# Attention batches: segment sums gathered into three rounds of twelve tiles, and two transposes under one signal

## The edit

The eleven banks of a batch become three rounds: twelve tiles into four banks, twelve more, then eight into three. TensorE signals once per round, starts a round only when the copies of the one before are signalled, and always uses banks 4 to 7 in the same places. ScalarE copies the full banks of a round in one instruction, and the last, partly filled bank in a second one. The one-hot build and the copy wait on rounds in place of banks. The transposed weights lose their own signal: the one behind the transposed maxima stands for both. Batches, gathers, ring buffers and the arithmetic stay.

```diff
+        ROUND = 4 * PER_BANK
+        GPB = -(-BT // ROUND)
-        GPB = -(-BT // PER_BANK)
...
-        def sums_bank(k, g):
-            m = GPB * k + g // PER_BANK
-            return PS[:, 4 + m % 4, (g % PER_BANK) * SW:(g % PER_BANK + 1) * SW]
+        def sums_bank(g):
+            return PS[:, 4 + g % ROUND // PER_BANK, (g % PER_BANK) * SW:(g % PER_BANK + 1) * SW]
...
                 def take_sums(n):
-                    for g in range(0, BT, PER_BANK):
-                        m = GPB * n + g // PER_BANK
-                        width = min(PER_BANK, BT - g)
-                        act.wait_ge(s["seg_sums"], m + 1)
-                        c_.activation(out_rows[n % 2][:, g:g + width, 0:SW],
-                                      PS[:, 4 + m % 4, 0:width * SW].rearrange("p (t f) -> p t f", f=SW), ACT.Copy)\
-                          .then_inc(s["sums_taken"], 1)
+                    for g in range(0, BT, ROUND):
+                        act.wait_ge(s["seg_sums"], GPB * n + g // ROUND + 1)
+                        full = min(ROUND, BT - g) // PER_BANK
+                        rest = min(ROUND, BT - g) - PER_BANK * full
+                        last = c_.activation(out_rows[n % 2][:, g:g + PER_BANK * full, 0:SW].rearrange("p (k t) f -> p k t f", k=full),
+                                             PS[:, 4:4 + full, 0:PER_BANK * SW].rearrange("p k (t f) -> p k t f", f=SW), ACT.Copy)
+                        if rest:
+                            last.then_inc(s["sums_part"], 1)
+                            act.wait_ge(s["sums_part"], n + 1)
+                            last = c_.activation(out_rows[n % 2][:, g + PER_BANK * full:BT, 0:SW],
+                                                 PS[:, 4 + full, 0:rest * SW].rearrange("p (t f) -> p t f", f=SW), ACT.Copy)
+                        last.then_inc(s["sums_taken"], 1)
...
-                    need(act, "weights_turned", n)
+                    need(act, "tops_turned", n)
                     act.wait_ge(s["logits"], n + 1)
                     c_.activation(weight, logit, ACT.Exp).then_inc(s["weights"], 1)
-                    act.wait_ge(s["weights_turned"], n + 1)
+                    act.wait_ge(s["tops_turned"], n + 1)
...
-                    act.wait_ge(s["tops_turned"], n + 1)
...
                 for h in range(H):
-                    last = t_.transpose(PS[:, 2, h * BT:(h + 1) * BT], weight[:, h * P:(h + 1) * P], ident[0:BT, 0:BT])
-                last.then_inc(s["weights_turned"], 1)
+                    t_.transpose(PS[:, 2, h * BT:(h + 1) * BT], weight[:, h * P:(h + 1) * P], ident[0:BT, 0:BT])
...
             def segment_sums(n):
                 for g in range(BT):
-                    m = GPB * n + g // PER_BANK
-                    if g % PER_BANK == 0:
-                        need(pe, "sums_taken", m - 3)
+                    if g % ROUND == 0:
+                        need(pe, "sums_taken", GPB * n + g // ROUND)
...
-                    last = t_.matmul(sums_bank(n, g), onehot[:, g, :], ring[n % RING][:, g, 0:SW], start=True, stop=True)
-                    if g % PER_BANK == PER_BANK - 1 or g == BT - 1:
+                    last = t_.matmul(sums_bank(g), onehot[:, g, :], ring[n % RING][:, g, 0:SW], start=True, stop=True)
+                    if g % ROUND == ROUND - 1 or g == BT - 1:
                         last.then_inc(s["seg_sums"], 1)
...
             def make_hot(n, k):
                 for x in range(4):
-                    need(dve, "seg_sums", GPB * (n - 1) + (8 * x + 7) // PER_BANK + 1 if n else 0)
+                    need(dve, "seg_sums", GPB * (n - 1) + (8 * x + 7) // ROUND + 1 if n else 0)
```

More of the change, by code:

```diff
@@ L278, in gnn_kernel @@
                      "gru_gates", "gru_rz", "gru_pre", "gru_n", "gru_new", "gru_back", "gru_done", "vecg_loaded",
-                     "group_in", "dve_chain", "low_copied0", "low_copied1", "bias_clear", "no_sums_stored", "x_ready", "h_turned", "hT_ready", "xw_done",
+                     "group_in", "dve_chain", "sums_part", "low_copied0", "low_copied1", "bias_clear", "no_sums_stored", "x_ready", "h_turned", "hT_ready", "xw_done",
                      "table_ready", "table_stored", "bias_set", "first_rows", "first_stored", "rows_in_0", "rows_in_1",
                      "rows_in_2", "terms_in0", "terms_in1", "scores_turned", "scores_taken", "logits", "weights",
-                     "weights_turned", "tops_turned", "weights_in", "tops_in", "weighed", "hot_ready", "seg_sums", "sums_taken",
+                     "tops_turned", "weights_in", "tops_in", "weighed", "hot_ready", "seg_sums", "sums_taken",
                      "sums_stored0", "sums_stored1", "far_clear", "far_in0", "far_in1", "far_turned", "group_done", "far_back",
```

## The computation

```python
def _gat(x, src, dst, W, a_src, a_dst, b):
    xw = (x @ W).reshape(n, H, FH)                    # H = 4 heads, FH = 32
    al_s = jnp.einsum('nhf,hf->nh', xw, a_src)
    al_d = jnp.einsum('nhf,hf->nh', xw, a_dst)
    e = jax.nn.leaky_relu(al_s[src] + al_d[dst], NEG_SLOPE)
    m = jax.ops.segment_max(e, dst, num_segments=n)
    ee = jnp.exp(e - m[dst])
    den = jax.ops.segment_sum(ee, dst, num_segments=n)
    alpha = ee / den[dst]
    out = jax.ops.segment_sum(alpha[:, :, None] * xw[src], dst, num_segments=n)
    return out.reshape(n, H * FH) + b
```

## Where the time went without the edit

| what | value |
|---|---|
| time before, median of 3 runs | 8475.6 us (8472.11 to 8484.42) |
| profiled execution: its own time | 8466.09 us |
| profiled execution: span | 8464.2 us |
| GpSimd busy | 3436.8 us (41%) |
| TensorE matmul busy | 4614.7 us (55%) |
| VectorE busy | 3523.2 us (42%) |
| ScalarE busy | 1253.0 us (15%) |

### Its profile

How to read it: one execution, slowest core, us unless ns; L and a number is a source line. 1 busy time by engine, 2 the same in 40 slices (tenths; PEclk the granted TensorE clock), 3 DMA queues, 4 the chain that set the end, 5 groups by cost and what they waited for, 6 DMA issues and landing times.

```text
span 8464.2 us, 80629 instructions
## 1 busy us (share of the span) xinstructions
PE 4614.7 (55%) x33211; PEld 3755.4 (44%) x33212; DVE 3523.2 (42%) x3436; ACT 1253.0 (15%) x2302; POOL 3436.8 (41%) x3466
## 2 busy tenths in 40 slices
PE   6999799799699998132332333324133233233233
PEld 6999588488487444122222222223122222222222
DVE  8999710828460004233333333335133333333335
ACT  3555200000000003011111111111011111111111
POOL 1121000000000000766666666662766666666652
PEclk9999999899899999555555555556555555555556
DMA  4333444344445991234433434441244344344341
GB/s 145 126 131 131 160 180 196 127 179 166 177 194 181 201 200 26 53 97 100 105 100 101 105 99 101 105 98 44 54 106 105 95 106 105 95 105 104 96 110 42
DMA packets 991635, 1005.08 MB, mean 119 GB/s; under 512 B 461063, under 2 KB 914797, under 8 KB 975494
## 3 DMA queue, kind: packets, MB, share of 16 engines
q1 hardware_dynamic: 880278, 763.52, 29.2%
q0 software_dynamic: 111120, 238.43, 11.7%
HBM read 560.09 MB, written 341.93 MB: 107 GB/s over the span
## 4 chain that ended last, share of the span: by engine, by line
another core or an unknown queue 31%; PE 10%; issue 9%; DVE 6%; ACT 4%; SPq 1%; DMA 1%; DVEq 0%; ACTq 0%
PE PS L1208 6%; ACT arena L829 3%; SPq L467 1%; DVE arena L1772 1%; DVE arena L1781 1%; DMA arena<-segment_resets 1%; PE PS L1131 1%; PE PS L1240 0%; PE PS L1194 0%; ACT arena L839 0%; PE PS L1127 0%; DVE arena L1864 0%; DVE arena L1865 0%; PE PS L1252 0%
## 5 line engine op out<-in xcount | busy, mean ns | idle before, releaser
L698 POOL DMA_INDIRECT arena<-table,arena x3136 | 3018.2, 962 | 1427.9 <-issue 927.5
L1208 PE MATMUL PS<-arena 128*128 128x132 f32 x6272 | 1170.4, 357 | 1804.5 <-issue 1413.5
L1208 PEld LDWEIGHTS PS<-arena 128*128 128x128 f32 x6272 | 1059.0, 258 | 1931.2 <-issue 1544.2
L1772 DVE TENSOR_TENSOR arena<-PS,arena 128x1024 f32<-128x1024 f32 x392 | 470.9, 1222 | 2096.8 <-remote 1993.0
L979 PE MATMUL PS<-arena 128*128 128x256 bf16 (+1 forms) x11025 | 1190.2, 270 | 3.3 <-issue 2.7
L979 PEld LDWEIGHTS PS<-arena 128*128 128x128 bf16 x11025 | 1057.2, 98 | 126.0 <-issue 5.5
L829 ACT ACTIVATE arena<-PS 128x396 f32<-128x396 f32 (+1 forms) x1078 | 506.3, 492 | 3704.9 <-remote 2830.1
L911 PE MATMUL PS<-arena 128*128 128x49 bf16 x7936 | 804.4, 278 | 23.9 <-DVE arena L1427 21.5
L911 PEld LDWEIGHTS PS<-arena 128*128 128x128 bf16 x7936 | 776.1, 150 | 55.1 <-issue 45.1
L1194 PE MATMUL PS<-ident,arena 32*128 32x32 f32 x392 | 61.3, 293 | 1202.1 <-ACT arena L839 1190.8
L682 POOL DMA_INDIRECT segment_terms<-arena,bias_idx x98 | 101.0, 1031 | 1330.9 <-DVE arena L1717 1302.8
(11 more groups left out here) (337 smaller groups left out, 3577.7 us busy)
## 6 DMA issues: line engine op xcount, KB each, us to landing
arena<-counts SPq DMA_DIRECT2D x93, 3136.0 KB
segment_sums<-arena SPq DMA_DIRECT2D x98, 2176.0 KB
counts<-arena SPq DMA_DIRECT2D x31, 3136.0 KB, 9.4
arena<-table,arena POOLq DMA_INDIRECT x3136
table<-arena SPq DMA_DIRECT2D x2, 3332.0 KB
arena<-segment_terms SPq DMA_DIRECT2D x98, 64.0 KB
arena<-segment_resets SPq DMA_DIRECT2D x98, 64.0 KB
node_parts<-arena SPq DMA_DIRECT2D x1, 4704.0 KB, 16.9
```

Of the source, the lines that this page charges most:

```text
L698: g_.indirect_dma_start(out=ring[n % RING][:, i, :], out_offset=None, in_=table_d[j][:, :], in_offset=bass.IndirectOffsetOnAxis(ap=other[: ...
L1208: last = t_.matmul(sums_bank(n, g), onehot[:, g, :], ring[n % RING][:, g, 0:SW], start=True, stop=True)
L1772: v_.tensor_tensor(onehot[:, 8 * x:8 * x + 8, :], PS[:, 3, 0:P].unsqueeze(1).broadcast_to([P, 8, P]), places[:, t:t + 8].unsqueeze(2).broa ...
```

## On the chip

The kernel now needs 2.4% more time.

The change made the kernel slower: 8669.9 us against 8472.4 us, a ratio of 1.0238 (95% interval 1.0221 to 1.0255). The profiled execution's span went from 8464.2 to 8699.7 us, 235.5 us more; that execution of the change took 8701.5 us, 31.6 us above the median. Ratios leave out executions at a lower granted clock, here one of ten of the kernel with the merged signal alone (9558.1 us, clock 0.62 in place of 0.737).

The account below looks back on a forecast made before the run. GpSimd's gathers were taken to bound the attention batches, with 500 us of waits as the most to win (7975 us). About half of each 5 us wait, 98 times 2.3 us or 225 us, gave 8250 us, range 7990 to 8540.

Parts of the forecast that it names:

- GpSimd sets the pace, and its wait for the last signal of an earlier batch is the most that can be won: Attention batches: gathers set the pace; GpSimd waits 500 us in all, the most the change can give back (7975 us).
- A first signal that comes at once and two late ones of 5 to 9 us: A batch's segment sums: three signals left of eleven, the late two adding 10 to 18 us.
- The estimate of 25 to 33 us for a batch's sums: First matmul to GpSimd's release: 11 us arithmetic, 4 us copies, 10 to 18 us late signals, in place of 41.
- The rounds cost two copies of four banks, about 2 us each, on the path: Between rounds of sums: no overlap with copies, four banks at 0.50 us each, about 2 us, twice per batch.
- One signal for two transposes: Signals from TensorE to ScalarE: the change leaves one of two for the transposes; no separate size given.
- GpSimd's pauses let the late signals through, so count on half of the gain: GpSimd's waits per batch: about half of the 5 us won, 98 batches times 2.3 us, 225 us.
- 98 such waits: GpSimd's wait for an earlier batch's last signal, counted once per batch: 98 batches times 2.3 us gained.
- The way to the other side: Without pauses signals cost up to 16 us, missed rounds lengthen batches about 2 us: 8670 us; slower by over 0.2%, 0.22.

## Looking back

### Why the prediction was wrong

The prediction was 8250 us, faster; the kernel took 8669.9 us, slower by 2.4%. The main cause: TensorE now waits for every bank of a round to be copied before it multiplies the next, and the signal that the second round's copy hangs on comes so late that in 53 of the 92 refills of a ring buffer that must wait it falls into the pause in which GpSimd already waits for these sums. The copy (1.49 us), the third round's matmuls (3.89 us in one batch of the trace) and its signal then lengthen the pause itself: these 53 pauses last 10.0 us on average, and before the change 90 of 92 lasted 4.4 to 5.7 us. GpSimd's waits for a ring buffer grew from 500.4 to 707.2 us; with the 22.8 us more that it waits at the ends of the layers that is 229.6 of the 235.5 us by which the profiled span grew.

**GpSimd sets the pace, and its wait for the last signal of an earlier batch is the most that can be won.** Right as to the pace. Its gathers take 1.25 us each before and after, and in the kernels with all their gathers the loss goes with its waits: 506, 560, 591, 634 and 707 us at ratios of 1.0014, 1.0078, 1.0078, 1.0155 and 1.0238. That little of the wait could be won in this way is told further down.

**"A first signal that comes at once and two late ones of 5 to 9 us."** This is the step that failed. I put the delay of a signal at 5 to 9 us, which is the spacing of late signals when four banks are in flight. Measured as the copy's start less the modelled end of the last matmul, the first round's signal takes 0.3 us (median of 98 batches), but the second's 25.2 us (half of them between 10.9 and 28.4). Counted from the start of a refill, the copy of 24 tiles starts at 41.3 us in the median; with eleven signals under the same barrier, where it is the eighth bank's, at 40.7 us. Under this barrier a signal that stands for four banks arrives no sooner than the last of four, so leaving out eight of eleven bought no time. The estimate of 25 to 33 us for a batch's sums became more than 40: the last round's copy starts 46.6 us after the refill begins.

**The rounds cost two copies of four banks, about 2 us each, on the path.** The copy was put a little too long (it takes 1.49 us), and its place was not thought through. What was lost was the overlap. Before, the last bank's two tiles needed the seventh bank's copy, which had started before GpSimd's pause in 75 of 92 refills. With the barrier put alone into the kernel before, eleven signals kept, the last eight tiles need the eighth copy, in time in 43 of 92, and the kernel is 1.55% slower. With that barrier relaxed by one copy the loss is 0.78%.

**One signal for two transposes.** Alone it costs 0.14%; I gave it no price, and it needs none.

**GpSimd's pauses let the late signals through, so count on half of the gain.** The observation was borne out: without gathers for 92 of 98 batches the second round's signal took 0.03 us, a batch some 19 us and the kernel 6090.9 us. But what follows from it is the other sign. Whatever still waits when the pause begins is done one step after another inside the pause; the change put a copy, 8 tiles and a signal there. Nor was half of the wait there to be won: in the 39 refills in which the second round's copy came in time the pause still lasted 4.5 us in the median (2.9 to 5.7), since the last signal came only in the pause itself. The five of these pauses under 4 us were each followed by one of 12.6 to 17.4 us. The sum also counted 98 such waits where the trace has 92.

**The way to the other side.** The prediction named a missed round that must wait, copy and multiply while GpSimd stands, put it at 8670 us and gave being slower a chance of 0.22. That is the mechanism that was measured. That its time was met within a microsecond is luck: no row gave the 2 us per batch, which are a mean over pauses of some 10 and of some 4.5 us, and its condition, that GpSimd goes without pauses, held in none of the 92 refills. The kernel before has a wait of 16.30 us, ScalarE's for one signal while GpSimd doesn't stop, and the sum used 5 to 9 us instead.

The Trainium skill, page "TensorE: Matmul & The Clock Gate", section "The cost: per-tile semaphore tail", says that increments on matmuls serialize at about 26 ns each and that a single one on the last tile saves them. By that page the eight signals left out would save some 0.2 us a batch, an estimate. Without gathers nothing in the trace speaks against it (0.03 us from the last matmul to the copy); beside gathers the delay of one signal, 25.2 us in the median for the second round, outweighs that saving by far, and the measurement decides.

What stays open: the barrier put alone into the kernel before (1.55%) and the shared signal of the transposes alone (0.14%) make 1.69 of the 2.38%, if they add. The rest comes with fewer signals and larger copies together, and isn't divided: how much of it is the 1 us by which a four-bank copy is longer than a bank's 0.50 us wasn't tried. That fewer signals cost by getting through later is not shown: with rounds of two banks and the overlap kept (six signals, 0.78% slower) the sums came earlier than before, 33.7 in place of 44.2 us after a refill's start for 24 tiles, and the whole loss sits in the refills after a wait under 4 us. Why a long pause follows a short one isn't shown either; that the next batch's signals got too little time to come through is the likely reading. Nor is it known why, with the barrier relaxed, the seventh copy came at 38.9 us, and at 27.5 us with the full barrier.

### What to carry to other kernels

Before several signals are replaced by one, see what the finer ones let overlap: in this kernel a signal per bank with four banks in flight hid most of the late deliveries, and the barrier put them on the path. The delay of one signal isn't read from the spacing of several in flight; look for a place in the trace where one stands alone. And where an engine's pause is what ends the cycle, count what is still left to do when the pause begins: each step that moves past that point is paid in full, as the third round was here. Ask also what ends the pause: here it was a signal that came only after GpSimd had stopped, so earlier sums shortened the pause by little.

### What the runs showed of the hardware that was not expected

While GpSimd issues gathers back to back, TensorE's signals reach ScalarE and VectorE late: 25.2 us in the median for the change's second round, and up to 47.5 us at the start of a layer. The trace's record of the semaphore is as late: in 95 of 98 batches the second round's copy starts 0.02 us after the recorded step (for the other three the record is missing). ScalarE's signals are not held: in all 98 batches TensorE starts 0.05 us after the end of the first round's copy, while GpSimd gathers in nearly all of them (in one of them its copy starts at 4441.13 us and takes 1.49, and TensorE starts at 4442.67).

It isn't the bytes: with 32 bytes per row in place of 544 the queue moved 45.49 in place of 238.43 MB, and GpSimd's waits stayed at 701.9 us. Without gathers the lateness is gone (0.03 us). Nor does it end with the transfers: in the trace of the change the last packet of a refill ends 1.3 us after GpSimd's last gather in the median, and the first copy to start in a pause starts 4.2 us after that gather, and at the starts of the two layers 13.7 and 11.8 us. Which part of a gather does it was not tried.

The Trainium skill, page "Perfetto Trace Analysis", section "Tensor Engine Instruction (MATMUL, LD_WEIGHTS)", says that a matmul's end in the profile is computed and that its signal is pushed only when PSUM has acknowledged the writes. So no run here tells whether the last of these matmuls really finishes late or only its signal is given late.
